# Matmuls of the identity into an unread PSUM bank, put into waits of TensorE in a two-layer decoder

## The edit

`keep_busy` issues `count` float32 matmuls of the 128 x 128 identity with the 512 columns of the four identities side by side, each written to the same PSUM bank, without a wait and without a semaphore. Nothing reads what they write: bank 3 in the layer norms and bank 6 in the attentions are started anew by the work that uses them. Six stand at the head of TensorE's program in each of the six layer norms. In the first causal attention three stand between the scores of the first two groups and the projection of the other attention's keys, in the second four at the same place, and in both six after the second scores, ahead of the transposes.

```diff
+def keep_busy(nc, m, bank, count):
+
+    for _ in range(count):
+        nc.tensor.matmul(m.bank[:, bank, :], m.ident[:, 0, :], m.ident[:].rearrange("p n q -> p (n q)"), start=True, stop=True)
 
 
 def layer_norm(nc, m, tag, tiles, fetch=None):
@@ -114,6 +120,7 @@
 
             @block.tensor
             def _(pe):
+                keep_busy(nc, m, 3, 6)
                 for j, t in enumerate(tiles):
                     pe.wait_ge(s_xn, j + 1)
                     for k in range(KD):
@@ -1607,8 +1614,12 @@
                 if not context:
                     pe.wait_ge(s_kk, 2)
                     pe.wait_ge(s_vc, 1)
+                    keep_busy(nc, m, 6, 3)
                     keys_of.project(nc, m, pe)
+                else:
+                    keep_busy(nc, m, 6, 4)
                 scores(1)
+                keep_busy(nc, m, 6, 6)
                 for g in range(G):
                     transposes(g)
                     if g:
```

## The program it belongs to

```python
x = x + gated_delta_attention(layernorm(x))          # layer 0: 32 heads, chunks of 64
x = x + latent_attention(layernorm(x), ctx_512)      # 16 heads, 1601 keys
x = x + gated_mlp(layernorm(x))                      # 256 -> 1024 -> 256
x = x + causal_attention(layernorm(x))               # layer 1: 16 heads of 16, 4 key heads, rope
x = x + causal_attention(layernorm(x), ctx_512[:, :256])   # queries from x, keys and values from the context
x = x + experts(layernorm(x))                        # 64 experts, top 8, width 96

def _layernorm(x, axis=-1, eps=1e-05):
    m = jnp.mean(x, axis=axis, keepdims=True)
    v = jnp.var(x, axis=axis, keepdims=True)
    return (x - m) / jnp.sqrt(v + eps)
```

## Where the time went without the edit

| | before |
|---|---|
| time, median of 3 | 993.92 us (991.84 to 998.66) |
| the profiled execution's own time | 991.47 us |
| its span on the slowest core (core 4) | 989.6 us |
| spans of all cores | 971.3 to 989.6 us |
| TensorE matmul busy | 852.7 us, 86% of the span, 5744 matmuls |
| VectorE, ScalarE, GpSimd busy | 517.3, 311.6, 250.7 us |
| mean granted TensorE clock of core 4 | 0.869 |

### One profiled run, no edit

One profiled execution on the slowest core, in us unless ns is written; L12 is line 12 of the kernel. 1 busy time (PEld: TensorE's weight loads), 2 busy tenths in 40 slices (PEclk: granted clock), 3 DMA queues, 4 the chain that ended last, 5 costly groups with the idle time before them and its releaser, 6 DMA issues. The chain is left out here.

```text
span 989.6 us, 14594 instructions; the slowest of 8 cores (971.3 to 989.6 us)
## 1 busy us (share of the span) xinstructions
PE 852.7 (86%) x5744; PEld 700.6 (71%) x5744; DVE 517.3 (52%) x1012; ACT 311.6 (31%) x664; POOL 250.7 (25%) x191
## 2 busy tenths in 40 slices
PE   4687999969999799979968997999999677867998
PEld 3586988869878799769846774555666466856666
DVE  1859963898619985286620134766664126041111
ACT  3714322333213232102210114666665013231211
POOL 0466004740237403370130001333332000000121
PEclk9879999989979799779985668999999788555899
DMA  6402000220002000100009490000000590000330
GB/s 178 173 1 85 2 2 1 88 86 1 2 1 87 1 2 1 41 3 2 2 11 258 124 315 6 2 1 1 2 1 1 162 367 1 0 1 0 120 120 6
DMA packets 11027, 55.81 MB, mean 56 GB/s; under 512 B 2576, under 2 KB 3984, under 8 KB 6736
## 3 DMA queue, kind: packets, MB, share of 16 engines
q1 hardware_dynamic: 10816, 54.62, 16.7%
q10 hardware_dynamic: 144, 0.26, 0.1%
HBM read 54.69 MB, written 0.13 MB: 55 GB/s over the span
## 5 line engine op out<-in xcount | busy, mean ns | idle before, releaser
L1300 POOL TENSOR_SCALAR mla_prob<-mla_prob,mla_rec 128x1601 f32<-128x1601 f32 x32 | 51.3, 1603 | 191.6 <-DVE mla_rec L1364 191.6
L884 DVE SCALAR_TENSOR_TENSOR dn_ct<-dn_raw,dn_cw,dn_ct 128x256 f32<-128x256 f32 x192 | 94.2, 561 | 1.7 <-ACT dn_ct L765 1.7
L777 ACT ACTIVATE dn_Y<-bank 128x512 f32<-128x512 f32 x80 | 43.5, 600 | 160.5 <-PE bank L672 160.2
L637 PE MATMUL bank<-dn_T,dn_Y 128*128 128x128 f32 x512 | 65.9, 292 | 11.7 <-DVE dn_T L946 11.7
L637 PEld LDWEIGHTS bank<-dn_T,dn_Y 128*128 128x128 f32 x512 | 64.2, 208 | 12.3 <-DVE dn_T L946 12.3
L1343 DVE TENSOR_REDUCE mla_nh<-bank 128x1 f32<-128x800 f32 x64 | 60.7, 987 | 12.7 <-PE bank L1239 12.4
L637 PE MATMUL bank<-dn_X,dn_MT 128*128 128x128 f32 x512 | 63.9, 286 | 3.6 <-DVE dn_X L933 3.6
L637 PEld LDWEIGHTS bank<-dn_X,dn_MT 128*128 128x128 f32 x512 | 62.9, 203 | 4.1 <-DVE dn_X L933 4.0
L853 POOL TENSOR_TENSOR dn_R<-dn_vp,dn_ks 128x512 f32<-128x512 f32 x8 | 10.0, 1267 | 201.8 <-DVE dn_ks L972 201.8
L1239 PE MATMUL bank<-mla_rot,mla_q 64*128 64x400 f32 (+1 forms) x256 | 56.6, 549 | 4.3 <-ACT mla_prob L1316 2.8
L567 PE MATMUL bank<-xnT,dn_w 128*128 128x256 f32 x256 | 58.0, 386 | 2.0 <-DVE dn_AT L923 1.2
(11 more groups left out here) (272 smaller groups left out, 1636.8 us busy)
## 6 DMA issues: line engine op xcount, KB each, us to landing
moe_ring<-in_m_w SPq DMA_DIRECT2D x16, 1152.0 KB, 15.3
dn_w<-in_dn_w SPq DMA_DIRECT2D x4, 2048.0 KB, 7.7
mla_tall<-in_mla_tall SPq DMA_DIRECT2D x8, 704.0 KB, 7.9
dn_wz<-in_dn_wz SPq DMA_DIRECT2D x4, 1024.0 KB, 7.7
dn_wo<-in_dn_wo SPq DMA_DIRECT2D x4, 1024.0 KB, 4.9
mla_low<-in_mla_low SPq DMA_DIRECT2D x8, 192.0 KB, 6.8
ffn_gate<-in_f_gate SPq DMA_DIRECT2D x1, 1024.0 KB, 9.2
ffn_up<-in_f_up SPq DMA_DIRECT2D x1, 1024.0 KB, 11.4
```

What stands on the lines that cost most here:

```text
L637: last = nc.tensor.matmul(m.bank[:, bank, P * j:P * j + P], lhsT(j), rhs(j), start=True, stop=True)
L777: nc.scalar.activation(Y[:, g], bank(("y", l, g)), ACT.Copy).then_inc(am.sem, 1)
L884: t.scalar_tensor_tensor(out=ct[s][:, ch, j], in0=raw[:, ch, j, i:i + SEQ], scalar=cw[s][:, j, ch, i:i + 1], in1=ct[s][:, ch, j], op0=ALU. ...
L1300: nc.gpsimd.tensor_scalar(prob[:, u % 2, :], prob[:, u % 2, :], rec[:, u % 2:u % 2 + 1], 1.0, ALU.mult, ALU.mult).then_inc(s_pn, 1)
```

## Expected

TensorE was taken to wait for a chain of VectorE, GpSimd and ScalarE or to work at half clock. First attention -1.7, second +1, experts +2 and earlier norms about 0 summed to +1.3 us: about 995 us, range 981 to 1001.

## Timing with the edit

The edit cost 1.2% of the run time.

The changed kernel takes 1003.71 us in the median, against 991.84 us for the kernel before in the same comparison: a ratio of 1.0118 (95% interval 1.0084 to 1.0152), some 12 us slower. Here and in the experiments a ratio is taken of the runs at the usual granted clock; two of the nine runs of the changed kernel (1059.15 and 1086.50 us) had a lower one on one or both dies. The prediction had said 995 us, with a range up to 1001.

The account below looks back on a forecast made before the run.

Parts of the forecast that it names:

- the price of one call: All added matmuls: 512 columns take about 0.45 us, at half clock 0.9; six take 2.7 or 5.4 us.
- +2: Sixth norm, before the experts: six matmuls from half clock outlast the wait, then routing idles TensorE again; +2 us.
- the 2 us that were forecast: Fifth norm: a raised clock gives back about 2 us in the transposes and the query projection.
- about as much as they return: Second attention, six matmuls before transposes that waited only 0.78 us: cost and return about equal.
- not 1.3: First attention, three matmuls before the context projection, on ScalarE's way to its first exponential: +1.3 us.
- not 0.3: Fourth norm: six matmuls at full clock last about as long as the wait, with 0.3 us of overshoot.
- The forecast was -1.7: First attention, all its terms together with its norm's: -1.7 us.
- about 0: Norms before the fourth, the MLP's included: added matmuls hidden or within the wait, about 0 us.
- The other way that had been named: Both attention loops: held clock stays full, some 9 us shorter each, 975 us; faster by over 1% had chance 0.2.
- the drop that the prediction expected in the loop: First attention's loop: its 17-column products do not raise the clock, so it drops there again; no size given.
- -1: First attention, six matmuls after the second scores: they cover idle time, so the first transposes run faster; about -1 us.
- in place of +1: Second attention with the fifth norm: overshoot of about 3 us against about 2 given back; +1 us.

## Afterwards

### Why the prediction was wrong

**The main cause.** The kernel became some 12 us slower because the added matmuls last twice as long as reckoned and outlast the short waits in the norm before the second attention, inside that attention and in the norm before the experts; in both norms the clock starts at half besides. The second attention with its norm grew by 4.7 us and the experts' part with its norm by 4.9 us in the median of the cores. Taking the added matmuls out of these two parts brought the kernel to 994.07 us (ratio to the kernel before 1.0016, interval 0.9974 to 1.0059); leaving all in place with half the columns brought it to 989.29 us (0.9964, 0.9940 to 0.9987).

**The step that failed: the price of one call.** The prediction read "eight matmuls of 256 columns take 1.89 us at full clock" from the MLP and made 512 columns 0.45 us, six of them 2.7 us, or 5.4 at half clock. But the row's x8 counts rows of the profile, two to a call, and not calls. The gate projection of a step has two blocks with two matmuls each, four calls in the source, and the row says x8; each added call came back as two rows as well (110 rows for 55 calls). One call of 512 columns is thus about 0.86 us at full clock. Six took 5.39 us at full clock (fourth norm, window at 1.00), 6.90 in the fifth norm (0.77), 8.36 in the sixth (0.63). The row and the source stood side by side before the prediction: dividing the row's count by the calls of the loop would have given it. The Trainium skill, "FP8 and Floating Point Precision", section "TensorE Precision Notes", says that true float32 makes four passes through the array; by it, taking a column for each clock cycle, 512 columns at 2.4 GHz would be an estimated 0.85 us for a call, and the trace agrees: two rows of about 0.43 us each, so that a row stands for two of the four passes.

**Then the overshoot, wait by wait.** The mechanism was as said: matmuls without a wait, put ahead of work on the same engine, delay that work by whatever they last beyond its wait. The waits were, on core 4 before the change (first statistics of the fourth norm and its transposes; query projection of the second attention; first statistics of the sixth norm, its transposes, the experts' first matmuls):

```profile
810.91 0.75 DVE L98 BATCH_NORM_STATS2 ln_stats<-x 128x6 f32<-128x256 f32 x2 [1.00 <-PEq L54]
...
813.37 1.11 PE L120 MATMUL bank<-ident,ln_xnorm 128*128 128x128 f32 x4 [4.25 <-DVE ln_xnorm L106]
...
869.70 3.55 PE L1555 MATMUL bank<-xnT,x_wq 128*128 128x128 f32 x16 [0.89 <-PEq L89]
...
909.59 0.43 DVE L98 BATCH_NORM_STATS2 ln_stats<-x 128x6 f32<-128x256 f32 x1 [1.11 <-PEq L54]
...
911.56 0.69 PE L120 MATMUL bank<-ident,ln_xnorm 128*128 128x128 f32 x2 [3.55 <-DVE ln_xnorm L106]
...
917.02 7.22 PE L1835 MATMUL bank<-moe_ring,xnT 128*128 128x384 f32 x16 [2.80 <-PEq L1763]
```

- In the sixth norm the wait was 2.0 us from the first statistics to the transposes; now it is 922.98 - 914.79 = 8.2. The experts' first matmuls start 5.5 us later (12.9 us after the first statistics, 7.4 before). The prediction had +2 for this; with the columns halved, the experts' part was 82.4 us against 80.4, just that +2. The clock bought there is hardly used: TensorE idles 2.80 us for the routing, the granted clock of the 2.3 us after that is 0.50 again, and the sixteen rows of the experts' first matmuls take 7.05 us, 7.22 before.
- In the fifth norm the transposes come 4.8 us later. The raised clock pays back 1.5 us in the query projection (2.02 us instead of 3.55) and 0.3 in the transposes, about the 2 us that were forecast.
- The six calls ahead of the second attention's transposes last 5.42 us. ScalarE has the first exponentials ready at 883.83, the transposes start at 888.27: 4.4 us late, where 0.8 us had been idle. The prediction had them cost "about as much as they return". The return is real but smaller: the whole part ends 4.8 us longer on this core, although the transposes started 7.3 us later. The four calls earlier in that part, for which the prediction had no term, about break even: they last 3.70 us where 2.63 had been idle, and the scores behind them take 1.15 us instead of 2.09.
- In the first attention the three calls took 2.77 us of ScalarE's way, not 1.3, and the norm's six overshot by 2.8, not 0.3. The six before the transposes held those up by another 1.6 us: ScalarE had the first exponentials ready at 838.35, the transposes began at 839.99. The forecast was -1.7; measured +1.8. Without any added matmul in the norms it was +1.9, so what the norm's six cost and what the clock they held gave back cancel here. With half the columns, the size that had been reckoned with, the part was 3.1 us shorter than before.

**What held.** In the fourth norm, behind the MLP's dense work, the added matmuls keep the clock (1.00 in their window): the query projection of the first attention takes 3.81 us instead of 5.21. In the MLP's own norm, for which the prediction had "about 0", the clock fell while they ran (0.50 over 779 to 780 us) and was back before they ended: the MLP's first eight rows take 1.97 us instead of 3.75, and the idle time before them is 1.33 us, no longer 5.02. All eight cores had these rows at half clock before (3.39 to 3.75 us) and have them at full now, but not all gained. Before, the rows started 6.7 to 7.2 us after the first statistics on four cores, whose part took 31.0 to 31.4 us, and 8.6 to 9.1 us on the other four, which took 34.0 to 34.3. With the change they start after 8.3 to 9.3 us and the part takes 31.1 to 32.0 us on all: where the start is put off by the added matmuls, that costs what the clock gives. The Trainium skill, "TensorE: Matmul & The Clock Gate", section "Why this matters for your kernels", advises against idle gaps between bursts of matmuls, and these rows agree as far as the clock goes. Here the length of what was put into the gaps decided.

**The other way that had been named,** the clock staying full through both loops for a time of about 975 us, did not come; the drop that the prediction expected in the loop did. Two groups ran at full clock (transposes 1.04 and 1.09 us), the third was back at half (1.97 us); so it was in both attentions with the change, but for one core that kept it for one group in the second, and in the second attention with half the columns and with the attentions' matmuls alone. Before the change the loop's window showed TensorE busy for all of its 5 us at 0.50. That it is the 17-column products which let the clock drop, as the prediction had it, no run tested.

**The sum.** The medians of the parts give +1.8 (first attention) + 4.7 (second) + 4.9 (experts) - 1.4 (MLP) = +10.0 us of the 11.9. The prediction's own sum had a slip besides: its terms for the first attention, -1.7, 0.3 of overshoot, +1.3 and -1, add to -1.1 and not to -1.7, as the overshoot was taken off in place of added; the total would have been +1.9. Nor was the price its only miss: with half the columns, where a call lasts what it had reckoned, the kernel was about 4 us faster than the one before (989.29 against 993.65 us), and not 1.3 us slower. The MLP's -1.4 and the larger gain of the first attention (-3.1) were not in it, and the second attention came out at -0.3 in place of +1. Delta attention was 3.0 us longer in the median with the change, but 1.9 us longer too, at 503.2 to 512.0 us over the cores, in a run without added matmuls in any norm, and TensorE still waits for a transfer for the gates after the first norm's matmuls (1.85 us idle). Whether the first norm's matmuls cost a microsecond or so there stays open; it is within what this part varies by itself.

### What to carry to other kernels

Price an instruction from a profile row only after dividing the row's count by the calls in the source: a float32 matmul stood there as two. Work added to fill a wait is free only up to the wait's length at the clock it will really run at, and the engine's own next work pays for all the rest; so compare its whole length with the idle time ahead of that next work (0.8 us here, and in a norm the 2.0 us from its first statistics to its transposes), place by place, before asking what the clock returns. The clock it buys counted here only where dense work of the same engine followed at once: a mean granted clock that rose from 0.869 to 0.898 went with a kernel 1.2% slower.

### What the runs showed of the hardware that was not expected

The same twelve matmul rows took 5.39, 6.90 and 8.36 us in the fourth, fifth and sixth norm, with a granted clock of 1.00, 0.77 and 0.63 in those windows: filling a wait was dearest where the clock was already down. In the MLP's norm the clock went down while the added matmuls ran, and rose again under them. Entered at full clock, the first attention's loop kept it for two groups and fell in the third, with TensorE busy for 1.68 us of the 4 us window before the fall; entered at half, it stayed there, busy for all 5 us of its window.
